# Storing the input x tile by tile in HBM: one long run per partition for the LayerNorm tiles, eight short runs for the residual rows

## The chip, the cores and the metric

The kernel runs on the 8 cores of one Trainium2 chip (trn2). The metric is the device time of the slowest core, in microseconds (us). Each core computes 1024 of the 2 x 4096 tokens, and the cores exchange nothing.

## The reference, cut to what matters

```python
x = L0_attn_x                                  # (2, 4096, 2048) f32
# state-space block, pre-norm inside, residuals around it
h = _layernorm(x, ln1_w, ln1_b) @ in_w + in_b
y = _ssm_heads(h, A, Bm, Cm, Dm)               # 16 heads, a scan along T
x2 = x + (y @ out_w + out_b)
m = _layernorm(x2, ln2_w, ln2_b)
attn = x2 + gelu(m @ w1 + b1) @ w2 + b2
x = _layernorm(x + attn)
# mixture of experts: 8 experts, top 2, and a shared expert
x = _layernorm(x + ffn(x, W_router, We_gate, We_up, We_down, Ws_gate, Ws_up, Ws_down))
```

x is read three times: it feeds the first LayerNorm, it is the residual of x2, and it is added again before the LayerNorm behind the state-space block.

## The kernel before, in words

All activations are kept feature-major: the partition is the feature within a chunk of 128, and the free dimensions are the chunk (NCH = 16) and the token. The host hands each core two copies of x in that order: `xo`, the core's own 1024 tokens, and `xp`, the 3072 tokens that precede them (zeros where there are none), which the core needs because it recomputes the state that the scan brings into its own part. Before the change they are `(128, 16, 1024)` and `(128, 16, 3072)`: for one partition and one chunk, all tokens of the array lie in one run.

Engines are programmed by a small recorder, `Plan`. Each engine runs its own list in the order in which the code appends to it; a wait is placed from the reads and writes that each operation names (L68). A DMA is an entry in the list of SP ("sync") or of POOL ("gpsimd") like any other, so it waits in line with what stands ahead of it there.

Stage 1, the front end (L399 to L465). Four sweeps of 1024 tokens, three over `xp` and the last over `xo`. A sweep takes 8 tiles of 128 tokens, one after the other, and then multiplies the normalized sweep by in_w.

```python
    xfm_bf = [fsc.sb("xfm_bf0", [128, NCH, 128], BF16, side="right")] * 2
...
        if kind == "prec":
            xbf, r_xbf = xfm_bf[i], r_xfmb[i]
            P.op("gpsimd", lambda g, s=src_ap, d=xbf: g.dma_start(
                out=d[:], in_=s), writes=[r_xbf], dma=r_xbf.name)
...
        for c in range(NCH):
            stats_chunk(stP_s[:], stP_q[:], r_stP,
                        xbf[:, c, :], r_xbf, 128,
                        first=(c == 0), last=(c == NCH - 1))
```

These are lines 379, 402 to 405 and 413 to 416. For each of the 16 chunks `stats_chunk` squares it on ACT (L351) and adds chunk and square up on PE (L353, L356); `stats_finish` turns the sums into mean and 1/sqrt(var) (L362 to L374, DVE and ACT); then DVE passes four times over the tile (L421, L424, L427, and L430, which writes `xt_sweep`).

A tile of `xp` is loaded by POOL into `xfm_bf` (L404, 128 partitions x 16 chunks x 128 tokens, cast to bf16 by the DMA). There is one such buffer, and the four DVE passes work in it, so the load of the next tile waits for the last pass (L430) of this one. A tile of `xo` is loaded twice: into `xfm_bf` by POOL (L410), for the sums alone, and into `xfm_f` in f32 by SP (L407), for the passes; there the next L410 waits only for the last matmul of the sums, L356. Behind the eighth tile's load stand POOL's first three weight loads of the sweep's product (L317, tile `wr`, one 128 x 16 x 128 column block of in_w each, already stored as one run of 8 KB per partition). The first tile of the next sweep is loaded while the product runs.

Ahead of everything SP issues nine small loads of constants (L279), each waiting for the one before; the last of them, `maskp`, opens the DVE and PE work.

Stage 3, the output projection (L790 to L814), loops over 16 row blocks m of 128 features and two token halves. At the first half SP loads the residual rows `xo[:, m, :]`, all 1024 tokens, into one of two buffers `xr` (L796); DVE adds product, bias and residual per half (L800), and after the second half ACT and PE take the sums of the LayerNorm, and SP stores x2 (L808) before it comes to the next `xr`. PE can't begin the next block before the sums are done. Stage 5, the second matrix of the feed-forward block (L863 to L888), does the same with two residuals: x2 into `xr` (L867) and `xo` into `xr2` (L870), for the adds L874 and L878. The mixture of experts (3800 us onward) doesn't read x.

The host part, `fmaj` in `make_in_maps` (L1169), writes the two arrays.

Of the kernel before, what the change touches and what calls it, by code (L numbers as in the profile page):

```python
# [15 lines left out]
NCH = 16  # L16
# [3 lines left out]
TC = 1024  # L20
TP = 3072
# [175 lines left out]
def build_nc(stage="full", taps=()):  # L197
# [6 lines left out]
        d_in[name] = nc.dram_tensor(name, list(shape), F32, kind="ExternalInput").ap()  # L204
        return d_in[name]

    xo_d = din("xo", (128, NCH, TC))
    xp_d = din("xp", (128, NCH, TP))
    din("maskp", (1, NGP))
    for nm in ("ln1w", "ln1b", "ln2w", "ln2b", "inb", "outb", "b2v"):  # L210
        din(nm, (128, 16))
# [222 lines left out]
    for sweep in range(4):  # L434
        own = (sweep == 3)
        for j in range(8):
            rh = r_xt_sweep[j // 4]
            if own:
                frontend_tile("own", xo_d[:, :, j * 128:(j + 1) * 128],
                              xt_sweep[:, :, j * 128:(j + 1) * 128], rh)  # L440
            else:
                tile = sweep * 8 + j
                frontend_tile("prec", xp_d[:, :, tile * 128:(tile + 1) * 128],
                              xt_sweep[:, :, j * 128:(j + 1) * 128], rh)

        if own:
            def evac(m, pst, prs, ti):
                g0 = (ti * 512) // L
                src = pst[:, 0:512].rearrange("p (g i) -> p i g", i=L)
                P.op("scalar", lambda sc, src=src, m=m, g0=g0: sc.activation(  # L450
                    u_own[:, m, :, g0:g0 + 16], src, AF.Identity,
                    bias=lncol("inb", m), scale=1.0),
                    reads=[prs, r_vecs], writes=[r_uo])
        else:
            def evac(m, pst, prs, ti, sweep=sweep):
                g0 = (sweep * 1024 + ti * 512) // L
                src = pst[:, 0:512].rearrange("p (g i) -> p i g", i=L)
                P.op("scalar", lambda sc, src=src, m=m, g0=g0: sc.activation(
                    u_prec[:, m, :, g0:g0 + 16], src, AF.Identity,
                    bias=lncol("inb", m), scale=1.0),  # L460
                    reads=[prs, r_vecs], writes=[r_up])

        proj_sweep(wr16, r_wr16, in_w_d, D, range(H), [(0, 512), (512, 512)],
                   lambda k, t0, tw: xt_sweep[:, k, t0:t0 + tw],
                   lambda t0: [r_xt_sweep[t0 // 512]], evac)  # L465
# [11 lines left out]
    if stage == "uproj":  # L477
        P.op("gpsimd", lambda g: g.dma_start(
            out=out_d[0:128, 0:512],
# [313 lines left out]
    def evac_op(m, pst, prs, ti):  # L793
        xrb, r_xrb = xr[m % 2], r_xr[m % 2]
        if ti == 0:
            P.op("sync", lambda s, m=m, d=xrb: s.dma_start(  # L796
                out=d[:], in_=xo_d[:, m, :]), reads=[],
                writes=[r_xrb], dma=r_xrb.name)
        t0 = ti * 512
        P.op("vector", lambda v, m=m, t0=t0, pst=pst, xrb=xrb: v.scalar_tensor_tensor(  # L800
            x2c[:, t0:t0 + 512], pst[:, 0:512], lncol("outb", m),
            xrb[:, t0:t0 + 512], ALU.add, ALU.add),
            reads=[prs, r_vecs, r_xrb], writes=[r_x2c])
        if ti == 1:
            P.op("scalar", lambda sc: sc.copy(x2bfc[:], x2c[:]),
                 reads=[r_x2c], writes=[r_x2bfc])
            stats_full(m, NCH - 1, x2bfc, r_x2bfc)
            P.op("sync", lambda s, m=m: s.dma_start(out=sx2_d[:, m, :],  # L808
                 in_=x2c[:]), reads=[r_x2c], writes=[r_sx2d], dma="sx2")
# [53 lines left out]
    def evac_f2(m, pst, prs, ti):  # L863
        xrb, r_xrb = xr[m % 2], r_xr[m % 2]
        xob, r_xob = xr2[m % 2], r_xr2[m % 2]
        if ti == 0:
            P.op("sync", lambda s, m=m, d=xrb: s.dma_start(  # L867
                out=d[:], in_=sx2_d[:, m, :]), reads=[r_sx2d],
                writes=[r_xrb], dma=r_xrb.name)
            P.op("sync", lambda s, m=m, d=xob: s.dma_start(  # L870
                out=d[:], in_=xo_d[:, m, :]), reads=[],
                writes=[r_xob], dma=r_xob.name)
        t0 = ti * 512
        P.op("vector", lambda v, m=m, t0=t0, pst=pst, xrb=xrb: v.scalar_tensor_tensor(  # L874
            x2c[:, t0:t0 + 512], pst[:, 0:512], b2s[:, m:m + 1],
            xrb[:, t0:t0 + 512], ALU.add, ALU.add),
            reads=[prs, r_vecs, r_xrb], writes=[r_x2c])
        P.op("vector", lambda v, t0=t0, xob=xob: v.tensor_add(  # L878
            x2c[:, t0:t0 + 512], x2c[:, t0:t0 + 512], xob[:, t0:t0 + 512]),
            reads=[r_xob], writes=[r_x2c])  # L880
        if ti == 1:
            P.op("scalar", lambda sc: sc.copy(x2bfc[:], x2c[:]),
                 reads=[r_x2c], writes=[r_x2bfc])
            stats_full(m, NCH - 1, x2bfc, r_x2bfc)
            P.op("sync", lambda s, m=m: s.dma_start(out=ssp_d[:, m, :],
                 in_=x2c[:]), reads=[r_x2c], writes=[r_sspd], dma="ssp")
# [245 lines left out]
def make_in_maps(inputs):  # L1132
# [34 lines left out]
        "Dm": np.ascontiguousarray(inputs["L0_attn_Dm"]),  # L1167
    }
    def fmaj(a):  # L1169
        return np.ascontiguousarray(  # L1170
            a.reshape(a.shape[0], NCH, 128).transpose(2, 1, 0))

    in_maps = []
    for c in range(8):
# [25 lines left out]
```

How the kernel before makes its waits and increments, by code:

```python
    def run_engine(self, eng, engine):  # L153
        for builder, waits, flagged, key in self.final[eng]:
            for s, v in waits:
                engine.wait_ge(s, v)
            ins = builder(engine)
            if key is not None:
                ins.then_inc(self.dsem[key], 16)
            elif flagged:
                ins.then_inc(self.csem[eng], 1)
```

## Time and profile before

| what | value |
|---|---|
| median of 2 runs | 6568.13 us (6566.07 to 6570.18) |
| the profiled execution | 6609.0 us |
| its span on the slowest core (core 7) | 6607.5 us; other cores 6575.3 to 6596.3 |
| TensorE busy, mean granted clock | 4728.8 us (72%), 0.825 |
| DVE, ACT, POOL busy | 1093.0, 1038.1, 352.2 us |
| front end, sweeps 1 to 4 | about 0 to 1400 us of the span |
| output projection | about 2477 to 2700 us |
| second feed-forward matrix | about 3215 to 3800 us |

Busy time counts what an engine executes, not what it waits for. The profile's chain follows the last instruction back through whatever released each step, so a transfer shows there only while something waited for it. A load's "us to landing" runs from the start of the issuing instruction to the semaphore.

### The profile page before, as it was taken

Reading aid. Unit: us, or ns where it says so; the run is one execution under the profiler, and the core shown is the slowest. Engines: PE = TensorE matmul, PEld = TensorE weight load, DVE = VectorE, ACT = ScalarE, POOL = GpSimd, SP = SyncE. Lnnn points to the kernel's source line nnn. Section 1 sums busy time; section 2 is a strip of 40 time slices with the busy share of each in tenths; the row PEclk is TensorE's granted clock in tenths of the full one; section 3 lists DMA queues with packets and bytes.
Section 4 is the critical chain, followed back from the end, with each engine's and each line's share of the span. In section 5 each row is a group of like instructions: output and inputs, shape, how many; then the busy total and the mean of one; then the engine's idle time right before and its main releaser. Section 6 shows DMA issues by size and latency. Waiting matters only on the chain.

```text
span 6607.5 us, 62407 instructions; the slowest of 8 cores (6575.3 to 6607.5 us)
## 1 busy us (share of the span) xinstructions
PE 4728.8 (72%) x22313; PEld 2057.9 (31%) x22313; DVE 1093.0 (17%) x1534; ACT 1038.1 (16%) x2080; POOL 352.2 (5%) x632
## 2 busy tenths in 40 slices
PE   1452617475454547499898849999999999999963
PEld 0121203132222222144333314444444444444421
DVE  2223131400000001400000141112122122122131
ACT  1111112223333331111100010000000000000022
POOL 0000000000000000000000000000000000000000
PEclk9975858575555558799999969999999999999975
DMA  1221313420000005344444334444444443344421
GB/s 23 38 36 24 50 18 62 77 34 3 2 3 2 3 1 128 99 77 77 86 109 112 80 85 76 79 67 71 68 74 70 70 74 67 68 74 70 65 31 51
DMA packets 191479, 380.61 MB, mean 58 GB/s; under 512 B 89298, under 2 KB 105682, under 8 KB 189138
## 3 DMA queue, kind: packets, MB, share of 16 engines
q0 software_dynamic: 152784, 301.01, 28.0%
q1 hardware_dynamic: 38402, 75.60, 3.3%
q8 instruction: 195, 3.19, 0.2%
q14 instruction: 98, 0.80, 0.0%
HBM read 652.37 MB, written 25.17 MB: 103 GB/s over the span
## 4 chain that ended last, share of the span: by engine, by line
PE 68%; ACT 10%; DMA 8%; DVE 7%; issue 6%; ACTq 0%; DVEq 0%; PEldq 0%; POOLq 0%; SPq 0%
PE mm L343 22%; PE mm L1040 12%; PE mm L1001 11%; PE mm L1011 11%; ACT sqbf L351 3%; PE pvy L577 2%; DMA xfm_bf<-xp 2%; PE stP_q L356 2%; PE phS L648 2%; DMA out<-otm 1%; ACT PPt L582 1%; ACT Pt L582 1%; DMA wrM<-weu 1%; ACT y_sb L730 1%; DVE xt_sweep L430 1%
## 5 line engine op out<-in xcount | busy, mean ns | idle before, releaser
L1001 PE MATMUL mm<-xAbf,wrM 128*128 128x512 bf16 x3520 | 828.5, 390 | 36.3 <-DMA wrM<-weg 36.3
L1011 PE MATMUL mm<-xAbf,wrM 128*128 128x512 bf16 x3520 | 811.8, 385 | 9.2 <-DMA wrM<-weu 6.2
L1040 PE MATMUL mm<-he,wrM 128*128 128x512 bf16 x3520 | 779.5, 385 | 44.0 <-DMA wrM<-wed 40.1
L343 PE MATMUL mm<-xt,wrT 128*128 128x512 bf16 x2048 | 445.0, 381 | 81.8 <-DVEq L102 81.8
L1001 PEld LDWEIGHTS mm<-xAbf,wrM 128*128 128x128 bf16 x3520 | 351.4, 100 | 477.1 <-issue 107.2
L1040 PEld LDWEIGHTS mm<-he,wrM 128*128 128x128 bf16 x3520 | 348.0, 99 | 475.5 <-issue 74.4
L353 PE MATMUL stP_s<-xfm_bf,ones_bf 128*128 128x128 bf16 x512 | 156.9, 307 | 467.9 <-DMA xfm_bf<-xp 417.2
L1011 PEld LDWEIGHTS mm<-xAbf,wrM 128*128 128x128 bf16 x3520 | 344.9, 99 | 446.1 <-issue 75.7
L1007 ACT ACTIVATE t1b<-mm 128x512 bf16<-128x512 f32 x220 | 131.4, 597 | 2231.2 <-PE mm L1001 2197.8
L343 PE MATMUL mm<-h_ffn,wr 128*128 128x512 bf16 x2048 | 463.9, 390 | 21.4 <-DMA wr<-w 21.4
L343 PE MATMUL mm<-xt_sweep,wr 128*128 128x512 bf16 x2048 | 459.0, 388 | 26.4 <-DVE xt_sweep L430 19.0
L356 PE MATMUL stP_q<-sqbf,ones_bf 128*128 128x128 bf16 x512 | 134.9, 263 | 237.3 <-ACT sqbf L351 233.5
L343 PEld LDWEIGHTS mm<-xt,wrT 128*128 128x128 bf16 x2048 | 201.0, 98 | 325.8 <-issue 86.1
L1018 DVE TENSOR_TENSOR t2b<-mm,Cb 128x512 bf16<-128x512 f32 x176 | 121.8, 692 | 1091.2 <-PE mm L1011 1073.2
L1046 DVE TENSOR_TENSOR xA<-xA,mm 128x512 f32<-128x512 f32 x288 | 198.1, 688 | 620.2 <-PE mm L1040 620.2
L343 PEld LDWEIGHTS mm<-h_ffn,wr 128*128 128x128 bf16 x2048 | 205.3, 100 | 277.0 <-issue 48.0
L343 PEld LDWEIGHTS mm<-xt_sweep,wr 128*128 128x128 bf16 x2048 | 203.5, 100 | 280.1 <-issue 49.3
L351 ACT ACTIVATE sqbf<-xfm_bf 128x128 bf16<-128x128 bf16 x512 | 158.2, 309 | 638.0 <-DMA xfm_bf<-xp 353.0
L353 PEld LDWEIGHTS stP_s<-xfm_bf,ones_bf 128*128 128x128 bf16 x512 | 53.3, 104 | 472.9 <-issue 472.5
L874 DVE SCALAR_TENSOR_TENSOR x2c<-mm,b2s,xr 128x512 f32<-128x512 f32 x32 | 24.0, 751 | 963.4 <-PE mm L343 963.4
L356 PEld LDWEIGHTS stP_q<-sqbf,ones_bf 128*128 128x128 bf16 x512 | 53.3, 104 | 354.4 <-issue 354.4
L362 DVE TENSOR_SCALAR mean<-stP_s 128x128 f32<-128x128 f32 x32 | 9.3, 292 | 893.2 <-PE stP_q L356 893.2
(172 smaller groups left out, 3048.2 us busy)
## 6 DMA issues: line engine op xcount, KB each, us to landing
wrM<-weg POOLq DMA_DIRECT2D x88, 512.0 KB, 6.1
wrM<-weu POOLq DMA_DIRECT2D x88, 512.0 KB, 6.1
wrM<-wed POOLq DMA_DIRECT2D x128, 352.0 KB, 4.9
wr<-in_w POOLq DMA_DIRECT2D x64, 512.0 KB, 6.1
wrT<-w POOLq DMA_DIRECT2D x64, 512.0 KB, 6.2
wr<-w POOLq DMA_DIRECT2D x16, 2048.0 KB, 15.4
xr<-xo SPq DMA_DIRECT2D x32, 512.0 KB, 7.8
xr<-sx SPq DMA_DIRECT2D x32, 512.0 KB, 7.3
```

The costliest lines, as they stand in the source:

```text
L343: t.matmul(pst[:, 0:tw], wsb[:, k, :], mov_fn(k, t0, tw), start=(k == 0), stop=(k == nk - 1), skip_group_check=True),
L351: P.op("scalar", lambda sc: sc.activation(sqbf[:, sq0:sq0 + tw], xbf_ap, AF.Square), reads=[r_x], writes=[r_sqbf])
L353: P.op("tensor", lambda t: t.matmul(ps_sum, ones_bf[:], xbf_ap, start=first, stop=last, skip_group_check=True), reads=[r_x, r_const], writ ...
L356: P.op("tensor", lambda t: t.matmul(ps_sq, ones_bf[:], sqbf[:, sq0:sq0 + tw], start=first, stop=last, skip_group_check=True), reads=[r_sqb ...
L577: t.matmul(pvy[pb][:, 0:take * 128], myntop[:], buf[:, (1 + done) * 128:(1 + done + take) * 128], start=True, stop=True, skip_group_check= ...
L582: buf=buf: sc.copy(buf[:, (kk + 1 + done) * 128:(kk + 1 + done + take) * 128], pvy[pb][:, 0:take * 128]),
L648: P.op("tensor", lambda t, k=k, a=a, bnd=bnd, myph=myph: t.matmul(myph[:, a:bnd], ptk(PtB, k), v_ownb[:, a - k * NGO:bnd - k * NGO], start ...
L1001: P.op("tensor", lambda t, k=k, t0=t0, wg=wg: t.matmul(pg[:, 0:512], wg[:, k, :], xAbf[:, k, t0:t0 + 512], start=(k == 0), stop=(k == nk - 1),
L1007: P.op("scalar", lambda s, t0=t0: s.activation(t1b[:, t0:t0 + 512], pg[:, 0:512], AF.Silu), reads=[r_pg], writes=[r_t1b])
L1011: P.op("tensor", lambda t, k=k, t0=t0, wu=wu: t.matmul(pu[:, 0:512], wu[:, k, :], xAbf[:, k, t0:t0 + 512], start=(k == 0), stop=(k == nk - 1),
L1040: pst=pst: t.matmul(pst[:, 0:512], wd[:, k, :], src[:, k, t0:t0 + 512], start=(k == 0), stop=(k == nk - 1), skip_group_check=True),
L1046: P.op("vector", lambda v, m=m, t0=t0, pst=pst: v.tensor_add(xA[:, m, t0:t0 + 512], xA[:, m, t0:t0 + 512], pst[:, 0:512]), reads=[prs], wr ...
```

## The change

The two copies of x are stored tile by tile: `[tile of 128 tokens][partition][chunk][token in the tile]`. The bytes that arrive in each SBUF buffer, the buffers, the engines' lists and all waits stay the same; what changes is the pattern in which five kinds of DMA read HBM.

- L404, L410 and L407 (tile loads): a partition's 16 x 128 values are now one run of 8 KB instead of 16 runs of 512 B.
- L796 and L870 (residual rows): a partition's 1024 tokens are now 8 runs of 512 B, 1 MiB apart, instead of one run of 4 KB.

```diff
-    xo_d = din("xo", (128, NCH, TC))
-    xp_d = din("xp", (128, NCH, TP))
+    xo_d = din("xo", (TC // 128, 128, NCH, 128))
+    xp_d = din("xp", (TP // 128, 128, NCH, 128))
...
-                frontend_tile("own", xo_d[:, :, j * 128:(j + 1) * 128],
+                frontend_tile("own", xo_d[j],
                               xt_sweep[:, :, j * 128:(j + 1) * 128], rh)
...
-                frontend_tile("prec", xp_d[:, :, tile * 128:(tile + 1) * 128],
+                frontend_tile("prec", xp_d[tile],
                               xt_sweep[:, :, j * 128:(j + 1) * 128], rh)
...
             P.op("sync", lambda s, m=m, d=xrb: s.dma_start(
-                out=d[:], in_=xo_d[:, m, :]), reads=[],
+                out=d[:].rearrange("p (a t) -> p a t", a=8), in_=xo_d[:, :, m, :].rearrange("a p t -> p a t")), reads=[],
                 writes=[r_xrb], dma=r_xrb.name)
...
             P.op("sync", lambda s, m=m, d=xob: s.dma_start(
-                out=d[:], in_=xo_d[:, m, :]), reads=[],
+                out=d[:].rearrange("p (a t) -> p a t", a=8), in_=xo_d[:, :, m, :].rearrange("a p t -> p a t")), reads=[],
                 writes=[r_xob], dma=r_xob.name)
...
     def fmaj(a):
+        nt = a.shape[0] // 128
         return np.ascontiguousarray(
-            a.reshape(a.shape[0], NCH, 128).transpose(2, 1, 0))
+            a.reshape(nt, 128, NCH, 128).transpose(0, 3, 2, 1))
```

## Rows read from the trace of the kernel before

**Rows 1.** The page's chain that ended last, shares of the span by line.
```profile
PE mm L343 22%; PE mm L1040 12%; PE mm L1001 11%; PE mm L1011 11%; ACT sqbf L351 3%; PE pvy L577 2%; DMA xfm_bf<-xp 2%; PE stP_q L356 2%; PE phS L648 2%; DMA out<-otm 1%; ACT PPt L582 1%; ACT Pt L582 1%; DMA wrM<-weu 1%; ACT y_sb L730 1%; DVE xt_sweep L430 1%
```

**Rows 2.** Timeline, tile 2 of sweep 1: start, us, engine line op [idle before <- releaser].
```profile
48.66 1.15 POOL L404 DMA_DIRECT2D xfm_bf<-xp  x1 [44.24 <-DVE xt_sweep L430]
...
56.88 0.31 ACT L351 ACTIVATE sqbf<-xfm_bf 128x128 bf16<-128x128 bf16 x1 [17.78 <-DMA xfm_bf<-xp]
```

**Rows 3.** Tile loads by line: L404 (durations in ns, landing in us), then L410's landing.
```profile
L404 POOL DMA_DIRECT2D xfm_bf<-xp x24: 1140/1141/1293, 3.1 to 983.0; - x24
...
DMA to landing us min/median/max: 6.4/6.7/11.6
...
DMA to landing us min/median/max: 5.8/6.1/11.0
```

**Rows 4.** The chain in order of time, its DMA pieces: start us, us, what.
```profile
4.64 5.75 DMA lnv<-ln2w
...
10.46 1.60 DMA lnv<-ln2b
...
48.66 8.13 DMA xfm_bf<-xp
...
246.59 11.63 DMA xfm_bf<-xp
...
616.64 8.56 DMA xfm_bf<-xp
...
4365.67 5.26 DMA wrM<-weg
```

**Rows 5.** The weight loads of line L317: in_w's row, and landing over all 524.
```profile
L317 POOL DMA_DIRECT2D wr<-in_w x64: 528/528/555, 247.7 to 1384.6; - x64
...
DMA to landing us min/median/max: 4.0/6.1/28.6
```

**Rows 6.** DMA, 290.00 to 297.00 us, 40 slices of 0.175 us; one load, issued at 290.64.
```profile
GB/s 0 0 0 0 0 0 0 0 0 0 0 0 0 0 0 0 0 0 0 23 211 117 117 257 94 281 94 304 187 140 304 187 234 140 257 47 0 0 0 0
...
wr<-in_w POOLq DMA_DIRECT2D x1, 512.0 KB, 6.2
```

**Rows 7.** DMA, 1384.60 to 1391.60 us, the same slices; one load, issued at 1384.60.
```profile
GB/s 0 0 0 0 0 0 23 117 47 0 47 117 117 211 234 234 257 140 257 187 187 211 211 281 47 70 0 0 0 0 0 0 0 0 0 0 0 0 0 0
...
wr<-in_w POOLq DMA_DIRECT2D x1, 512.0 KB, 5.1
```

**Rows 8.** DMA, 82.73 to 89.73 us, the same slices; one tile load; queue: packets, MB, share.
```profile
GB/s 0 0 0 0 0 0 0 0 0 0 6 63 75 54 98 143 158 184 177 176 180 180 183 183 181 162 167 174 186 129 38 26 22 23 19 9 0 0 0 0
...
q0 software_dynamic: 2064, 0.52, 76.6%
```

**Rows 9.** The f32 tile loads of xo, line L407, the same two lines.
```profile
L407 SPq DMA_DIRECT2D xfm_f<-xo x8: 539/540/647, 19.5 to 1270.7; - x8
...
DMA to landing us min/median/max: 5.6/5.8/11.5
```

**Rows 10.** The chain in order of time, end of sweep 4.
```profile
1259.00 11.03 DMA xfm_bf<-xo
...
1286.05 2.24 DVE xfm_f L421
```

**Rows 11.** Timeline of the output projection, one residual load and its two adds.
```profile
2505.61 0.38 SPq L796 DMA_DIRECT2D xr<-xo  x1
...
2513.95 0.75 DVE L800 SCALAR_TENSOR_TENSOR x2c<-mm,lnv,xr 128x512 f32<-128x512 f32 x1 [8.90 <-PE mm L343]
...
2517.26 0.75 DVE L800 SCALAR_TENSOR_TENSOR x2c<-mm,lnv,xr 128x512 f32<-128x512 f32 x1 [2.56 <-PE mm L343]
```

**Rows 12.** Landing of the residual loads: L796 (output projection), then L870 (second matrix).
```profile
DMA to landing us min/median/max: 3.8/7.6/7.9
...
DMA to landing us min/median/max: 5.6/14.8/16.8
```

**Rows 13.** Timeline of the second matrix, one residual load and the add that reads it.
```profile
3302.45 0.40 SPq L870 DMA_DIRECT2D xr<-xo  x1
...
3320.58 0.69 DVE L878 TENSOR_TENSOR x2c<-x2c,xr 128x512 f32<-128x512 f32 x1 [0.17 <-DVE x2c L874]
```

## The prediction

> **What bounds the kernel now.** I read the page first. Its chain [rows 1] belongs to TensorE's products, above all lines that don't read x; of what the change touches only one piece stands there by name, the tile loads of the front end, with 2% of 6607.5 us, about 150 us. The lists of POOL and SP hold the same instructions in the same order before and after, and so do the compute engines': no wait is added or taken away. What can change is how long five kinds of DMA take, so the question for each is who waits for it.
>
> Then the timeline of one tile [rows 2]. POOL issues the load at 48.66, when DVE's last pass has released the only buffer, and the first instruction that reads the tile starts at 56.88. In between the core does nothing else: the load is bare. That holds for tiles 2 to 8 of each sweep over `xp`, 21 loads, and for tiles 2 to 8 of the sweep over `xo`, 7 loads, where the load follows the last sum instead and DVE's passes run beside it without anybody waiting for them. The first tile of sweeps 2 to 4 lands while the product before it runs, and the first of all is ready before the constants are; these four are covered.
>
> Third, the loads in the chain [rows 3, 4, 10]. A tile load of `xp` lands 6.4 to 6.8 us after its issue when nothing stands behind it (17 of 18; I take 6.6), 8.13 for the first of them, and 11.63, 8.56 and about 8.5 for the eighth tile of a sweep, behind which POOL issues three weight loads at once. Of `xo` it is 6.0 (six loads; the median with the slow ones is 6.1) and 11.03 for the eighth.
>
> **The tile loads (L404, L410).** After the change each is the same DMA as a weight load of in_w: POOL's queue, 128 runs of 8 KB read, 4 KB written, cast to bf16. So the rows of the weight loads price it. Issuing takes 0.53 us [rows 5] instead of 1.14 [rows 3]. Landing is 6.2 us in one kind of row [rows 6] and 5.1 in another [rows 7]; and the first of three weight loads issued together, with the core idle as it is here, lands at 5.26 [rows 4]. The two kinds differ in the start. In rows 6 the first bytes move in the twentieth slice of 0.175 us, 2.7 us after the issue at 290.64; in rows 7 in the seventh, 1.05 us after it, 0.5 us behind the end of the issuing instruction. The tile load of today [rows 8] starts in the eleventh slice, 1.75 us after its issue and again 0.6 us behind the end of its longer instruction, so it is of the early kind. Its end is drawn out: from slice 31 on under 40 GB/s are moved, for some 1 us, by what is left of 2064 pieces. A load of 8 KB runs ends without that. So I expect between 5.1 and 6.2 us, nearer to the lower end, and take 5.5.
>
> The sum, at 5.5 us: 17 loads of `xp` by 6.6 - 5.5 = 1.1, plus 2.6 for the slow one, 21.3 us. The eighths of the three sweeps, 28.7 - 16.5, 12.2 us: today their 512-byte pieces share the engines with the weight loads' 8 KB pieces and lose; as the first of four equal loads they should land as the first of three does. Six of `xo` by 0.5, 3.0 us.
>
> The eighth of `xo` goes from 11.03 to 5.5, but something else is late next. The f32 copy of that tile (L407) is issued at 1270.7, when DVE has finished with the seventh, and its landing takes up to 11.5 us [rows 9], so it is there at 1282.2; DVE's first pass, which needs it, starts at 1286.05 today [rows 10]. Only 3.9 of the 5.5 us are left. For the other tiles of `xo` that load lands in 5.8 us [rows 9], while the next tile's sums, which DVE has to await anyway, still lie ahead; a faster L407 is worth nothing there.
>
> The start: the third constant's load takes 5.75 us instead of the 1.60 of its neighbour [rows 4], because the first tile load moves at the same time; the constants stand in one line, and the last of them opens the work. If the tile load is over sooner, so is this. Bounds 0 and 4.1 us; I take 1.5.
>
> Together 21.3 + 12.2 + 3.0 + 3.9 + 1.5 = 41.9, say 42 us.
>
> **The residual loads (L796, L870)** pay for it: 1024 pieces of 512 B instead of 128 of 4 KB. How much slower the transfer gets no row shows. From below: 3.8 us, the quickest landing of L796 today [rows 12]. From above: the f32 tile loads move twice the bytes in 512-byte pieces on the same queue and land in 5.8 [rows 9]. So alone it costs between 0 and 2.0 us. In the output projection L796 shares the engines with a weight load and a store and lands at 7.6. Issued at 2505.61, it is used by an add that starts at 2513.95, and the second add then sits idle 2.56 us for its product [rows 11]; only the second add holds up the sums, and with them PE. So a landing up to about 7.9 + 2.5 = 10.4 us costs nothing, and 7.6 + 2.0 = 9.6 is still inside. What is behind it on SP is the store of x2, which waits for the second add anyway. L870 lands at 14.8, at most 16.8 [rows 12]; its add starts 18.1 us after the issue and waits for the add ahead of it, not for the load [rows 13]. Both cost nothing; the cover is the product's own time.
>
> The bounds of the whole. With all tile loads of the late kind, 6.2 us, and the eighths at 8.5: 17 x 0.4 + 1.9 for `xp`, 3.2 for its eighths, -1.2 for `xo`, 2.5 for the last, 0 at the start: 13 us. With 5.1 everywhere: 28.5 + 13.4 + 5.4 + 5.5 + 4.1 = 57 us.
>
> The profiled execution took 6609.0 us, 41 us more than the median of the runs, 6568.1. The front end is the same in both as far as I can tell, so I take the 42 us off each: 6567 there, 6526 for the runs.
>
> **The rivals.**
>
> 1. The late start. If the shorter issue only lets the load wait longer for its start, all loads land at 6.2 and the gain is the lower bound, 13 us: 6555. For it: the median of all weight loads is 6.1 [rows 5], so most are of the late kind. Against it: the tile load of today starts early [rows 8]. Chance 0.18.
>
> 2. The pieces cost nothing. If landing follows bytes alone, the tile loads stay at 6.6, and nothing moves: 6568. For it: the loads of `xo`, in 512-byte pieces, land at 6.0, as early as most weight loads. Against it: the longer issue and the drawn-out end. Chance 0.05. The Trainium skill has this as a rule (DMA: Bandwidth & Descriptors, "Anatomy of one DMA"): a transfer takes about 2 us fixed plus its bytes at a fixed rate, and describing more pieces adds little; for this load that is an estimate of 4.4 us in either layout. The trace doesn't agree: 6.6 us with the short runs, 5.1 to 6.2 with the long ones, for the same bytes.
>
> 3. Slower: the residual loads of the output projection starve. If short pieces on SP's queue get their turn only when POOL's long ones are through, L796 lands late enough to hold the second add. It decides from a landing of 10.4 us. At 14.8, what L870 takes today beside a weight load four times as large, each of 15 blocks (the first has nothing before it) loses 4.4 us, 66 us; less 42 gained, 6592. For it: the constant's load, 8 KB on SP's queue, was held up by 4.1 us by one tile load [rows 4]. Against it: a weight load is done at 6.1 in the median [rows 5], after which the rest of 512 KB can't need 4 us more if 1 MB in such pieces lands in 5.8 [rows 9]. Chance 0.04. The same page ("Queues, rings and completion order") says that an engine changes between queues packet by packet, a packet holding several pieces, which would keep the residual's share; no row here shows that, and the held-up constant speaks against it.
>
> 4. More: the loads land in 4.0 us, the quickest of all weight loads [rows 5]. Another 1.5 us on 28 loads: 84 us in all, 6484. No load issued into an idle core does that. Chance 0.04.
>
> **How the numbers follow.** The forecast, 25 to 57 us off, has the rest, 0.69. The range runs from 6506, 5 us below the 5.1 us bound at 6511 for what runs differ by, to 6563, which takes in rival 1 and half of what lies between it and no change. A difference of 2% (131 us) is about what a measurement of this kernel can tell from no change. All 28 bare loads together last some 196 us and even at 4.0 us give back 84, so faster by over 2% has 0.01; slower by over 2% would need rival 3 at more than twice its price, 0.01; within 2%, 0.98.
>
> **What would show it right or wrong.** The tile loads' landing: 5.5 us (6.2: rival 1; 6.6: rival 2) and POOL's instruction at 0.53 us. From one tile of `xp` to the next it takes 1.1 us less. The eighth of each sweep lands below 6 us; if it stays at 8 or more, 12 us of the sum are gone. In the output projection the second add still waits for the product; if the residual load stands as its releaser, rival 3 is at work. DVE's first pass of the last tile waits for the f32 load, not for the sums. The prediction is wrong if the median is above 6563, or if the gain is there but not in the front end.

## The result and the profile after

| | us |
|---|---|
| forecast | 6526 (6506 to 6563) |
| ratio after to before | 0.9918, 95% interval 0.9893 to 0.9943 |
| that ratio of the median before, 6568.13 | 6514 (6498 to 6531) |
| the same two kernels, loaded again | 0.993, 0.9895 to 0.9965 |
| the kernel after, loaded again, median of the five executions in that ratio | 6527.0 (6517.5 to 6532.6) |

The change takes 0.82% off, and 0.70% when both kernels are loaded a second time: 54 and 46 us of 6568.13, where 42 (0.64%) were forecast. In many executions of either kernel one die ran at a lowered clock, on cores 0 to 3 in the profiled one of the kernel after: the ratios leave them out, and core 7, on the other die, is read here. The view of the cores, span and mean granted clock:

```profile
core 7: 6498.8 us, clock 0.831
die 0 (median of its cores): 6574.7 us, clock 0.820
die 1 (median of its cores): 6495.4 us, clock 0.831
```

The page after shows the change itself: the same 380.61 MB in 143351 packets instead of 191479. POOL's queue (q0) falls from 152784 to 91344, and SP's (q1) rises from 38402 to 51714.

```profile
DMA packets 143351, 380.61 MB, mean 58 GB/s; under 512 B 23762, under 2 KB 56530, under 8 KB 139986
...
q0 software_dynamic: 91344, 301.01, 26.9%
q1 hardware_dynamic: 51714, 75.60, 3.5%
```

The tile loads by line, core 7 after, answer to [rows 3, 9]: POOL's instruction takes 528 ns instead of 1141, and the `xp` tiles land at 5.1 us instead of 6.7 in the median.

```profile
L404 POOL DMA_DIRECT2D xfm_bf<-xp x24: 528/528/662, 3.1 to 946.4; - x24
...
DMA to landing us min/median/max: 5.0/5.1/7.3
...
L410 POOL DMA_DIRECT2D xfm_bf<-xo x8: 528/528/538, 1068.2 to 1214.4; - x8
...
L407 SPq DMA_DIRECT2D xfm_f<-xo x8: 327/328/359, 19.8 to 1226.4; - x8
...
DMA to landing us min/median/max: 5.5/5.9/6.9
```

On core 7 the front end, from the first instruction behind the constants to the first load of the scan's parameters, goes from 1386.1 to 1335.3 us. The scan behind it, in which no line changed, goes from 1070.5 to 1060.3. The longest of the later stages, the mixture of experts, is 2628.4 us where core 7 had 2665.7 before; but the cores of before spread from 2627 to 2666, and loaded again both kernels have a mean of 2630 to 2635 there. So there are two things to explain: 51 us where they were expected, and 10 where nothing was. (A stretch runs from the start of the first instruction named to the start of the next one named; the scan ends at the first residual load.)

### The profile page after: what moved, and what is told of

It reads as the page before. It is cut to its first block, busy times and chain, and to the rows that moved or that the text cites. A ratio compares the mean times of both kernels' runs of the same rounds, so it can differ in the third digit from the quotient of the medians.

```text
span 6582.3 us, 62407 instructions; the slowest of 8 cores (6491.4 to 6582.3 us)
## 1 busy us (share of the span) xinstructions
PE 4774.5 (73%) x22313; PEld 2072.9 (31%) x22313; DVE 1092.4 (17%) x1534; ACT 1037.9 (16%) x2080; POOL 334.1 (5%) x632
## 2 busy tenths in 40 slices
DMA packets 143351, 380.61 MB, mean 58 GB/s; under 512 B 23762, under 2 KB 56530, under 8 KB 139986
## 3 DMA queue, kind: packets, MB, share of 16 engines
q0 software_dynamic: 91344, 301.01, 26.9%
## 4 chain that ended last, share of the span: by engine, by line
PE 70%; ACT 10%; DVE 7%; issue 6%; DMA 6%; ACTq 0%; DVEq 0%; POOLq 0%; PEldq 0%; SPq 0%
PE mm L343 22%; PE mm L1001 12%; PE mm L1040 12%; PE mm L1011 12%; ACT sqbf L351 3%; PE pvy L577 2%; PE stP_q L356 2%; PE phS L648 2%; DMA xfm_bf<-xp 2%; ACT Pt L582 1%; ACT PPt L582 1%; DMA out<-otm 1%; ACT y_sb L730 1%; DVE xt_sweep L430 1%; DVE xfm_bf L424 1%
## 5 line engine op out<-in xcount | busy, mean ns | idle before, releaser
L1001 PE MATMUL mm<-xAbf,wrM 128*128 128x512 bf16 x3520 | 851.5, 398 | 34.9 <-DMA wrM<-weg 34.9
L1011 PE MATMUL mm<-xAbf,wrM 128*128 128x512 bf16 x3520 | 833.0, 392 | 3.3 <-DMA wrM<-weu 2.5
L1001 PEld LDWEIGHTS mm<-xAbf,wrM 128*128 128x128 bf16 x3520 | 356.8, 102 | 492.8 <-issue 180.3
L1011 PEld LDWEIGHTS mm<-xAbf,wrM 128*128 128x128 bf16 x3520 | 352.7, 100 | 447.6 <-issue 125.6
L343 PE MATMUL mm<-xt_sweep,wr 128*128 128x512 bf16 x2048 | 459.4, 388 | 26.1 <-DVE xt_sweep L430 20.0
L343 PE MATMUL mm<-h_ffn,wr 128*128 128x512 bf16 x2048 | 460.3, 388 | 20.6 <-DMA wr<-w 20.6
L353 PE MATMUL stP_s<-xfm_bf,ones_bf 128*128 128x128 bf16 x512 | 156.8, 306 | 416.7 <-DMA xfm_bf<-xp 377.6
L353 PEld LDWEIGHTS stP_s<-xfm_bf,ones_bf 128*128 128x128 bf16 x512 | 53.2, 104 | 421.7 <-issue 421.4
L1087 PE MATMUL mm<-ident_f,xA 128*128 128x128 f32 x128 | 51.3, 446 | 140.0 <-ACT otm L1090 81.6
## 6 DMA issues: line engine op xcount, KB each, us to landing
wr<-w POOLq DMA_DIRECT2D x16, 2048.0 KB, 15.3
```

Of the source, the lines that this page charges most:

```text
L343: t.matmul(pst[:, 0:tw], wsb[:, k, :], mov_fn(k, t0, tw), start=(k == 0), stop=(k == nk - 1), skip_group_check=True),
L353: P.op("tensor", lambda t: t.matmul(ps_sum, ones_bf[:], xbf_ap, start=first, stop=last, skip_group_check=True), reads=[r_x, r_const], writ ...
L1001: P.op("tensor", lambda t, k=k, t0=t0, wg=wg: t.matmul(pg[:, 0:512], wg[:, k, :], xAbf[:, k, t0:t0 + 512], start=(k == 0), stop=(k == nk - 1),
L1011: P.op("tensor", lambda t, k=k, t0=t0, wu=wu: t.matmul(pu[:, 0:512], wu[:, k, :], xAbf[:, k, t0:t0 + 512], start=(k == 0), stop=(k == nk - 1),
```

## The experiments

Unless said otherwise a number is the mean over the 8 cores of the profiled execution, and "front end" and "scan stage" are the two stretches just named. The clean pair to hold them against is the kernel after loaded again, front end 1336.1, and the kernel before loaded again, 1381.8: 45.7 us.

The host part follows each edit of an array's shape and isn't shown.

**One array at a time.** The kernel after with `xo`, and what reads it, in the old layout, then with `xp` in the old one:

```diff
-    xo_d = din("xo", (TC // 128, 128, NCH, 128))
+    xo_d = din("xo", (128, NCH, TC))
```
```diff
-    xp_d = din("xp", (TP // 128, 128, NCH, 128))
+    xp_d = din("xp", (128, NCH, TP))
```

> Only xp is stored tile by tile; xo keeps the old layout, for its tile loads and for the residuals. If the gain of each part stands alone: tiles of xp every 31.0 us instead of 32.6 (their load lands at 5.1), tiles of xo every 19.8 as before (load at 6.0), L796 lands at 7.6 as before; from the first constant used to the first load of A about 1337 us on a core that nothing disturbs (before 1380, changed kernel 1328). If the two layouts help each other through HBM, the parts of xp gain less than that. The scan stage: 1060 us if its 10 us hang on xp's layout, 1070 if on xo's, anything from 1057 to 1071 if they come from the moment at which it starts.

> Only xo is stored tile by tile; xp keeps the old layout. If each part stands alone: tiles of xp every 32.6 us, tiles of xo every 18.75 (load at 5.1), L796 at about 8.1; the front end about 1371 us. The scan stage: 1070 us if its 10 us hang on xp's layout, 1060 if on xo's, anything between if they come from the moment at which it starts.

Measured: 6533.0 and 6545.0 us, beside 6563.2 for the kernel before on that chip. Front end 1344.8 with `xp` alone, 37.0 us less than before, and 1371.3 with `xo` alone, 10.5 less. The sum, 47.5, is the 45.7 of both to 2 us: the two parts don't touch each other. But the scan stage is 1070.8 in the first and 1047.4 in the second, although neither changes a line of it.

**Short runs in one block, long runs spread out.** A tile of `xp` became two things at once: one run per partition, and one block of 1 MiB. The first kernel stores a tile as one block but chunk by chunk, so that a partition still has 16 runs of 512 B; the second keeps the 8 KB runs and puts the partitions 192 KB apart.

```diff
-    xp_d = din("xp", (TP // 128, 128, NCH, 128))
+    xp_d = din("xp", (TP // 128, NCH, 128, 128))
...
-                frontend_tile("prec", xp_d[tile],
+                frontend_tile("prec", xp_d[tile].rearrange("c p t -> p c t"),
```
```diff
-    xp_d = din("xp", (TP // 128, 128, NCH, 128))
+    xp_d = din("xp", (128, TP // 128, NCH, 128))
...
-                frontend_tile("prec", xp_d[tile],
+                frontend_tile("prec", xp_d[:, tile],
```

> Each tile of xp lies in one block of 1 MiB, as in the changed kernel, but in the order chunk, partition, token: a partition's values are again 16 runs of 512 B. Theory of the runs (number and length of the pieces set the landing): POOL's instruction 1.14 us, landing 6.4 to 6.8, a tile of xp every 32.6 us, the eighth of a sweep 8 us or more. Theory of the block (that a tile's bytes lie together in HBM sets the landing): landing near 5.1, a tile every 31 us. A gain from both lands between, 5.5 to 6.3.

> The other half of the same question: runs of 8 KB, but a partition's tiles lie together, so the 128 runs of one load are 192 KB apart. Theory of the runs: POOL's instruction 0.53 us, landing 5.1, a tile every 31.0 us, front end 1328 us as in the changed kernel. Theory of the block: landing 6.4 to 6.8, a tile every 32 to 32.6 us.

The tile loads by line, core 7, of the first and then of the second:

```profile
L404 POOL DMA_DIRECT2D xfm_bf<-xp x24: 1140/1140/1293, 3.1 to 978.0; - x24
...
DMA to landing us min/median/max: 6.0/6.5/10.2
```
```profile
L404 POOL DMA_DIRECT2D xfm_bf<-xp x24: 528/528/662, 3.1 to 946.6; - x24
...
DMA to landing us min/median/max: 4.9/5.1/7.4
```

The instruction's 1140 or 528 ns and most of the landing go with the run. The block is not quite nothing: front end 1363.2 in the first kernel (6557.4 us), against 1371.3 with `xp` in the old layout, and 1336.1 in the kernel after, loaded again. So beside the new `xo` the new `xp` gives 35 us: 8 of them come with the block while the runs are short (the 18 plain loads take 114.4 instead of 119.4 us in sum, 0.3 each), and the other 27 with the run. With long runs the spread costs nothing that can be seen: 5.1 us either way. Of the second kernel only the tile loads are read.

**The residual rows as before.** The kernel after with a second copy of `xo` in the old layout, read by L796 and L870 alone.

```diff
+    xr_d = din("xof", (128, NCH, TC))
...
-                out=d[:].rearrange("p (a t) -> p a t", a=8), in_=xo_d[:, :, m, :].rearrange("a p t -> p a t")), reads=[],
+                out=d[:], in_=xr_d[:, m, :]), reads=[],
```

> The changed kernel, with the residual loads L796 and L870 reading a second copy of xo in the old layout (runs of 4 KB). If the residual loads cost nothing, as predicted: output projection 225 to 226 us, second matrix 581 to 587, both as in the changed kernel, while L796 lands at 7.6 instead of 8.1 and L870's slowest at 17 instead of 28. If they cost something, the output projection is shorter here by the part of the landing that passes the slack: 0.2 us a block, some 3 us.

Measured: 6537.6 us; front end 1332.6. With its 4 KB runs the load of the output projection lands at 7.6 to 9.1 us, taking the median of each core, and at 10.4 at most; in the kernel after, loaded again, with the 512-byte pieces, it is 8.0 to 8.9 and 11.3. The output projection takes 224.3 to 229.9 us with the 4 KB runs on cores 2 to 7 (cores 0 and 1 had a granted clock of 0.74 and 0.73 in that stretch, the others 0.80 to 0.82), 225.0 in the kernel after, loaded again, and 224.9 in the kernel before, loaded again. So the pieces on SP's queue cost nothing there that can be measured. The second matrix takes 584.7 in the kernel after, loaded again, against 581.8 with the 4 KB runs and 582.0 in the kernel before, loaded again; but over all kernels here it is 582.3 to 586.1 with the short pieces and 581.8 to 585.4 without, so a difference isn't shown.

**Weights behind the tile's arrival.** The eighth tile of a sweep still lands late (6.3 to 6.8 us on core 7 after). The kernel after, with the three weight loads behind it made to wait until the tile is there:

```diff
             P.op("gpsimd", lambda g, d=b, ap=ap, nk=nk: g.dma_start(
-                out=d[:, 0:nk, :], in_=ap), writes=[r], dma=r.name)
+                out=d[:, 0:nk, :], in_=ap),
+                reads=(self.after if i < self.R else []),
+                writes=[r], dma=r.name)
...
+                   after=[r_xfmb[0]])
```

> The changed kernel; the first three weight loads of each sweep wait until the eighth tile's load has landed. If the eighth is late only because these loads move beside it: it lands at 5.1 instead of 6.3 to 7.1, the front end is 5 to 7 us shorter than the changed kernel's 1328, and the weights, needed some 25 us later, are there in time. If it is late for another reason, its landing stays at 6.3 or more and nothing changes; if the weights come late, the product waits for them and the front end grows.

Measured: 6533.7 us; front end 1353.4, which is 17.3 longer, a miss. The chain of core 7 has the eighths at their best, and POOL's timeline, core 4, has the price:

```profile
234.16 5.00 DMA xfm_bf<-xp
...
593.39 5.04 DMA xfm_bf<-xp
...
953.81 5.13 DMA xfm_bf<-xp
```
```profile
234.11 0.53 POOL L408 DMA_DIRECT2D xfm_bf<-xp  x1 [30.40 <-DVE xt_sweep L434]
262.85 1.59 POOL L318 DMA_DIRECT2D wr<-in_w  x3 [28.21 <-DVE xfm_bf L431]
```

A wait on the tile became a wait on DVE's third pass over it, since the passes write the tile in place: the weights are issued 28 us later and the product, which used to begin under the passes, begins behind them, 6 us a sweep. What the run does show is where the eighths' excess comes from. With the weights later the three eighths take 14.9 to 15.3 us in sum on every core; in the kernel after, loaded again, it is 15.0 to 15.1 on cores 0, 2, 4, 6 and 20.3 to 21.5 on cores 1, 3, 5, 7. The same POOL list gives both, so the weights alone aren't it: it takes them and something in which two neighbouring cores differ. The eighth tile of sweep 1 in the chain of core 2 and then of core 3, kernel after loaded again:

```profile
236.45 5.00 DMA xfm_bf<-xp
...
238.52 7.33 DMA xfm_bf<-xp
```

**A delay ahead of the scan.** To see whether the scan stage's length hangs on the moment at which it starts, 24 idle copies on ACT are put between the last sweep and the scan, in the kernel after and in the kernel before. They compute nothing that is used.

```diff
+    for _ in range(24):
+        P.op("scalar", lambda sc: sc.copy(sqbf[:, 0:512], xt_sweep[:, 0, 0:512]),
+             reads=[r_xt_sweep[0]], writes=[r_sqbf])
```

> The changed kernel with 24 idle copies on ScalarE, some 14 us, between the last product of the front end and the scan stage; nothing else. If the scan stage's 10 us come from the moment (and the clock) in which it starts, its length moves away from 1058 to 1060.5, by up to 10 us either way, in all cores alike. If they are bound to the layout, it stays at 1060 (and the whole grows by the 14 us).

> The kernel before with the same idle copies. By the moment of the start: the scan stage's length moves away from 1067.5 to 1070.6. By the layout: it stays there.

Measured: 6547.1 and 6579.0 us, front end 14 and 17 us longer. Scan stage 1064.5 in the kernel after, which had 1059.5, and 1062.3 in the kernel before, which had 1069.4: longer in one and shorter in the other, by 5 and 7 us. By itself this doesn't tell whether the moment of the start counts, since each of the two was also loaded anew, and that alone moves the stage by more (below).

**Two tile buffers.** If the gain is only a bare wait, a load that is issued a tile ahead hides it in either layout. The buffer `xtm_bf`, which nothing reads, makes the room. The same edit in the kernel after and in the kernel before:

```diff
-    xtm_bf = [fsc.sb(f"xtm_bf{i}", [128, D], BF16, side="right") for i in range(2)]
-    xfm_bf = [fsc.sb("xfm_bf0", [128, NCH, 128], BF16, side="right")] * 2
+    xfm_bf = [fsc.sb(f"xfm_bf{i}", [128, NCH, 128], BF16, side="right")
+              for i in range(2)]
...
-    r_xfmb = [res("xfmb0")] * 2
+    r_xfmb = [res("xfmb0"), res("xfmb1")]
```

> The changed kernel with two tile buffers instead of one (in the place of a pair that nothing used), so that the next tile is loaded while this one is worked on. If the bare load is what the tile period contains beside the work: ACT and PE need 13.4 us for a tile's sums, DVE 12.0 us for the rest, and with the load covered the period falls from 31.0 to about 14 us in the sweeps over xp and from 18.75 to about 14 in the sweep over xo: 21 x 17 + 7 x 4.7, some 390 us off the front end, in all about 6.0% against the changed kernel. If DVE's passes and ACT's squares hold each other up, a period of 16 to 18 and some 300 us.

> The kernel before with two tile buffers. If the layout counts only because the load is bare: the same time as the changed kernel with two buffers, within 0.3%, since a landing of 6.6 us fits into the 14 us as well as one of 5.1. If the layout counts by itself (traffic, issue, the eighth tiles), up to 10 us more.

Measured: front end 1000 to 1003 us on cores 0 to 3 of the first kernel and 1007 to 1022 in the second, which took 6221.5 us; the time of the first is taken from its repeat below. From tile to tile it takes 16.3 us, not the 14 expected. The sums of a tile are 13.4 us of PE; the rest is the end of the statistics, where ACT, with the next tile's squares behind it, waits for DVE's reciprocal: 100.7 us in 32 tiles, 3.1 each, in this row of the view of tile `inv` (repeat below, core 4).

```profile
  ACT inv L374: 100.7, 32
```

Most of what the second buffer gives isn't the load. With one buffer it is 31.1 us from tile to tile of `xp` (kernel after, loaded again, core 4), 14.8 more than with two; the bare load is 5.1 of them. The other 9.7 are about DVE's four passes, 2.2 to 2.3 us each, which now run beside the next tile's sums.

**Both again, and the kernels themselves again.** No edit:

> The changed kernel once more, nothing edited. Theory 1 (the length of the scan stage, from the first instruction of the scan to the first residual load, belongs to the kernel as it was built): it is 1058 to 1061 us on every core again, as in the profile after. Theory 2 (it belongs to the loading or to the chip): it falls anywhere between 1046 and 1071 us. Front end on undisturbed cores 1327 to 1335 us by both; ratio to before 0.990 to 0.994.

> The kernel before once more, nothing edited, on the same chip. Theory 1 (belongs to the build): scan stage 1067 to 1071 us on every core again. Theory 2 (loading or chip): anywhere between 1046 and 1071 us, and not always longer than that of the changed kernel beside it. Front end on undisturbed cores 1381 to 1388 us by both.

> The changed layout with two tile buffers once more (as e9). If the load's length is all that the layout changes, then a load that is issued one tile ahead hides that length in either layout: front end 1000 to 1003 us as in e9, against 1007 to 1022 for the old layout with two buffers, so 5 to 20 us are left of the 46 to 52 of the single buffer, those of the eighths, of the sweep's first tiles and of the constants. If the layout also changes something that does not lie in the loads' wait, the difference stays near 46. Time by the first: about 6190 to 6215 us, by the second about 6170.

> The old layout with two tile buffers once more (as e10), on the same chip. Front end 1007 to 1022 us, time 6215 to 6230 us. The scan stage of either of the two kernels may lie anywhere between 1046 and 1071 us, if it belongs to the loading.

Measured, scan stage of the first loading and of the second:

| kernel | first | second | front end, second |
|---|---|---|---|
| before | 1067.5 to 1070.5 | 1067.4 to 1070.8 | 1381.8 |
| after | 1057.7 to 1060.5 | 1067.2 to 1069.1 | 1336.1 |
| before, two buffers | 1064.0 to 1067.6 | 1047.4 to 1050.2 | 1019.3 |
| after, two buffers | 1045.7 to 1046.2 | 1062.3 to 1066.6 | 1003.9 |

(The first cell of the last row is of cores 0 to 3.) In three of the four pairs the same kernel, nothing edited, has another scan stage when it is loaded again, alike on its cores both times. So the length belongs neither to the layout nor to the instructions, and the 10 us that it gave the kernel after are luck. Nor does the moment of the start explain it: on core 6 of the kernel after the scan begins at 1348.5 us in the first loading and at 1349.2 in the second, and takes 1058.0 and 1069.1. The times speak against the single execution: the executions of the kernel after that the ratios count have a median of 6516 us in the first comparison and 6527 in the second. A kernel that is loaded again was also built again and may run on another chip; which of these does it was not separated.

With two buffers the times are 0.9401 of before in both layouts, with intervals of 0.9379 to 0.9424 for the new one and 0.9377 to 0.9425 for the old: about 6195 us, 6% less than the kernel before and 5% less than the kernel after. PE's idle time that a tile load ends, which with one buffer takes in DVE's passes ahead of the issue, falls in the view of line L353 on core 4 from 414.5 and 370.9 us (one buffer, old and new layout, both loaded again) to this, first the old layout, then the new one:

```profile
  DMA xfm_bf<-xp: 62.9, 15
```
```profile
  DMA xfm_bf<-xp: 37.1, 16
```

Of the layout's 45.7 us in the front end 15.4 are left (1019.3 - 1003.9), a third, and in this pair the scan stage, longer by 16 in the new layout, took them back. What is left is again a wait for loads, as the two rows show. On core 4, where 21.5 are left, 11.6 lie in the old layout's eighth tiles of `xp`, which come 19.5 to 21.2 us behind the seventh instead of 16.6 to 16.8, and 6.0 in the other tiles of sweep 1.

## Where the forecast held, and which steps of it failed

The time, 6514 us, lies in the range, and the mechanism was right. What failed is one step in the conclusion and one term of the sum. The conclusion took 2% for what a measurement of this kernel can tell from no change and so put 0.98 on "within 2%", beside a sum that said faster by 0.64%; measured is 0.9918 with an interval that ends at 0.9943, which is faster and clear of no change. The term is the landing of a plain tile, put at 5.5 us between two kinds of row: it is 5.1, and that alone is worth 6.5 us on 18 loads. The sum, 41.9 us against 45.2 measured over the same terms, is off by less than that, because the eighths gave 3.7 less than forecast, and the plain loads of before took 2.4 less than it read.

The chain of core 7, kernel after loaded again, and below it kernel before loaded again; they answer to [rows 4, 10]:

```profile
4.74 5.12 DMA lnv<-ln2w
...
47.53 6.24 DMA xfm_bf<-xp
...
175.48 5.12 DMA xfm_bf<-xp
...
237.56 6.94 DMA xfm_bf<-xp
...
1198.65 5.06 DMA xfm_bf<-xo
1217.63 5.00 DMA xfm_bf<-xo
```
```profile
5.43 6.59 DMA lnv<-ln2w
...
51.25 6.51 DMA xfm_bf<-xp
...
182.00 6.62 DMA xfm_bf<-xp
...
247.56 11.28 DMA xfm_bf<-xp
...
1239.53 6.11 DMA xfm_bf<-xo
1259.96 10.39 DMA xfm_bf<-xo
```

Summed over such pieces, in us saved:

| term | forecast | after and before, core 7 | both loaded again, mean of 7 cores |
|---|---|---|---|
| 18 plain tiles of `xp` | 21.3 | 28.0 | 117.9 - 92.5 = 25.4 |
| three eighths of `xp` | 12.2 | 8.9 | 26.1 - 17.6 = 8.5 |
| six tiles of `xo` | 3.0 | 5.7 | 37.7 - 31.0 = 6.7 |
| eighth of `xo` | 3.9 | 4.8 | 9.1 - 5.5 = 3.6 |
| constants | 1.5 | -1.1 | 20.6 - 19.6 = 1.0 |
| sum | 41.9 | 46.3 | 45.2 |
| front end behind the constants | 40.4 | 50.8 | 45.7 |

(The constants' row is the time until the last of them has landed; the front end in the last row begins there, and its 45.7 is the mean of 8 cores. Of 8 cores one in each of the two profiles lacks a piece in its chain and is left out of the other rows.)

*What bounds it, and which loads are bare:* right. All of the saving that belongs to the change is in the front end, and the pieces account for it to within 1.5 us over the cores (44.2 for the 28 loads, 45.7 measured). Covering the load took two thirds of it away, and what was left sat where the load isn't wholly covered, so the price was the wait.

*The plain tile, 5.5 us:* the term that was mis-sized most. It is 5.1 (92.5 / 18), the early end of the two that the rows of before gave [rows 6, 7]. The forecast sat between the two kinds; the chip took nearly always the early one. On 18 loads that is worth 0.36 us each, 6.5 us. The loads of before took 2.4 us less in that loading than the forecast read, so 4.1 more are saved than forecast. For the six of `xo` it is 0.33 each, 2.0 us, and those of before took 1.7 more, together 3.7. (In the upper bound of the forecast, with 5.1 everywhere, the last tile is 11.03 - 5.1 = 5.9 and not 5.5, which moves the bound by 0.4.)

*The eighths, 5.5 us each:* failed in the other direction. Of the 3.7 us that are missing, 1.1 lie in the kernel after (17.6 instead of 16.5); the other 2.6 are not there in the mean of the cores, since the forecast read core 7, which has the slow eighths of its pair (28.5 us in sum, the third being 8.33 and not 8.5), for all cores. "As the first of four equal loads they should land as the first of three does" holds for one core of each pair of neighbours (0 and 1, 2 and 3, and so on); on the other they take 6.1 to 7.5. In six profiles (before and after, both again, `xo` alone, short runs in one block), 24 pairs, just one of each pair is the slow one, and it is the one that issues the eighth load of sweep 1 later, counted from the start of its own span. That the two share something is what this suggests; but the profiles don't show how the starts of two cores lie to each other, so that the later load meets what the neighbour has already issued is a guess, and no run here tried it.

*The eighth of `xo`, cut to 3.9 by the f32 copy:* the size came out, the reason did not. The f32 load of that tile got faster as well (11.5 to 6.9 us at most, above), and DVE's first pass follows the statistics without a wait, in the timeline of core 7, after again:

```profile
1237.87 0.95 DVE L372 RECIPROCAL inv<-t1s 128x128 f32<-128x128 f32 x1
1238.74 2.23 DVE L421 TENSOR_TENSOR xfm_f<-xfm_f,mean 128x2048 f32<-128x2048 f32 x1
```

So the sums set it and not the copy; on this core 10.39 became 5.00. The mean is smaller because cores with a quick eighth before had less to give.

*The constants, 1.5:* 1.0 over the cores, and below nothing on one of them. The third constant takes 5.1 us instead of 5.5 in the mean: beside the first tile load it stays about as long with either layout.

*The residual loads, nothing:* right in what they cost. On core 7 those of the output projection land at 8.1 us in the median and 9.4 at most, inside the forecast's 9.6 and the 10.4 from which they would have counted; over the 8 cores single ones land as late as 11.3, and the stage is still as long as before. Landing of L796, who waited for it, and landing of L870, core 7 after again, and three rows of its timeline, which answer to [rows 11, 12]:

```profile
  DVE x2c L800: 19.5, 2
...
DMA to landing us min/median/max: 3.8/8.1/9.4
...
DMA to landing us min/median/max: 5.9/15.7/29.6
```
```profile
2468.06 0.39 SPq L796 DMA_DIRECT2D xr<-xo  x1
...
2476.65 0.75 DVE L800 SCALAR_TENSOR_TENSOR x2c<-mm,lnv,xr 128x512 f32<-128x512 f32 x1 [9.15 <-PE mm L343]
...
2479.97 0.75 DVE L800 SCALAR_TENSOR_TENSOR x2c<-mm,lnv,xr 128x512 f32<-128x512 f32 x1 [2.56 <-PE mm L343]
```

The second add still idles 2.56 us for its product. Twice in 16 blocks an add did wait for the residual, but for the first half, of which PE has no need yet. Over the 8 cores it is 20 of 128 blocks, against 15 in the kernel before, loaded again, and never the second half. No add of the second matrix waits for the load of L870, in either kernel, though on core 7 one of these loads landed at 29.6 us.

*The rivals.* The late start is real but rare: in the kernel after, loaded again, 3 of core 7's 18 plain tiles of `xp` land at 5.9 to 6.2 us, and over the 8 cores 13 of 144 land above 5.7, all in sweep 1. DMA of such a load, issued at 47.53, and of an early one, issued at 175.48, in 40 slices of 0.175 us:

```profile
GB/s 0 0 0 0 0 0 0 0 0 0 47 94 117 70 187 70 164 117 211 234 117 117 140 187 94 211 164 70 257 70 164 70 23 0 0 0 0 0 0 0
...
xfm_bf<-xp POOLq DMA_DIRECT2D x1, 512.0 KB, 6.2
...
GB/s 0 0 0 0 0 0 70 117 0 94 0 117 70 257 117 304 140 304 164 211 234 140 281 164 164 47 0 0 0 0 0 0 0 0 0 0 0 0 0 0
...
xfm_bf<-xp POOLq DMA_DIRECT2D x1, 512.0 KB, 5.1
```

The bytes begin four slices later, 0.7 us. What decides between the two kinds was not found. The second rival, pieces that cost nothing, fell with the experiment on runs: 6.5 us for short runs and 5.1 for long ones, with the same bytes in the same block. The Trainium skill's rule that describing more pieces adds little (DMA: Bandwidth & Descriptors, "Anatomy of one DMA") doesn't hold for this load: POOL's instruction alone is 0.61 us longer with the short runs (1140 and 528 ns). The third, a starving residual, did not come: on core 7 the load's landing moved from 7.6 to 8.1. That agrees with the Trainium skill's section "Queues, rings and completion order" of the same page, by which an engine takes turns between queues. The fourth, 4.0 us, never came near.

*The chances.* The forecast's ratio, 0.9936, lies in both intervals. But the 2% that it took for what a measurement can tell was too coarse. The intervals are 0.25% and 0.35% wide to each side, so the measurement tells the two kernels apart: the kernel after is faster, by 0.6 to 1.1% on the first loading. A chance of 0.98 for "within 2%" was true and said too little. And the measured gain isn't all the layout's: 45.7 us belong to the front end, and some 10 came with the scan stage of that loading.

## What to carry to other kernels

Price a changed DMA by another DMA of the trace that already has its shape (queue, run length, cast), and count only those of its transfers for which somebody waits with nothing else to do; both together gave 42 us of the 46 to 51 measured in the front end. Before polishing the shape of a bare load, ask why it is bare: a second buffer took 6% where the layout took 0.7%, mostly by letting one tile's passes run beside the next one's sums, and left a third of the layout's gain in the front end. A fraction of a per cent needs each kernel loaded more than once, and the saving read in the stage that changed.

## What the runs showed of the hardware that was not expected

The scan stage, some 1050 us of short dependent steps without a big transfer, has a length that is alike on the 8 cores of a loaded kernel, to some 4 us, and differs by up to 25 us between the kernels here, none of which changes a line of it, as much as 19, in the mean of the cores, between two loadings of the same kernel. The stretch itself, core 7, is shown for the kernel after loaded again, and then for the kernel with only `xo` changed (columns: stretch, length, busy time of PE, PEld, DVE, ACT, POOL, granted clock, DMA share, GB/s; then the chain within it by line):

```profile
1359.70:2426.90 1067.20, 536.93 (x3600) 231.86 (x3600) 23.43 (x127) 386.86 (x752) 33.78 (x64) 0.58 0.02 3
...
by line: issue 17.6%; PE pvy L577 14.4%; PE phS L648 11.9%; ACT PPt L582 7.2%; ACT Pt L582 7.2%; ACT y_sb L730 5.9%; PE pagg L632 4.1%; PE pvy L623 3.4%; ACT ntop L592 3.3%; PE pvy L588 3.2%; ACT v_pre L627 2.0%; PE phS L708 1.9%; PE pagg L
```
```profile
1384.00:2433.00 1049.00, 538.91 (x3600) 232.50 (x3600) 23.38 (x127) 387.35 (x752) 33.83 (x64) 0.58 0.02 3
...
by line: issue 15.9%; PE pvy L577 14.6%; PE phS L648 12.5%; ACT PPt L582 7.4%; ACT Pt L582 7.4%; ACT y_sb L730 6.0%; PE pagg L632 4.1%; ACT ntop L592 3.4%; PE pvy L588 3.3%; PE pvy L623 2.7%; ACT v_pre L627 2.7%; PE phS L708 1.9%; PE pagg L
```

The engines are busy for the same time, to 2 us, and the clock is the same. What differs is the chain's "issue", time in which an engine waited for nothing that the profile shows: 15.9% of 1049.0 us, 167, in the short one and 17.6% of 1067.2, 188, in the long one: 21 us more, in a stretch that is 18 longer. What makes an instruction issue later in one loading than in another was not found; where the loader puts the program would be a guess, and no run here tests it.

And the tile load's excess belongs to pairs: with the same lists on all cores and the new layout, one of two neighbours gets its eighth tile at 5.0 us and the other near 7 (6.1 to 7.5), in both loadings of the kernel after; with the weight loads moved behind the tile both have it at 5.0 to 5.1.
